# One of two heads of an output projection in three f16 passes, and a scan output returned by scatters

### What does this kernel compute?

```python
x = x + L0(gn(x))            # 5x5 correlation features, a 1x1 convolution, relu
x = x + L1(gn(x))            # below
x = x + L2(gn(x))            # 512 x 512 product and bias
x = x + L3(gn(x))            # 512 x 512 product and bias
# x: (8, 512, 32, 32) float32: 8 images, 512 channels, 1024 tokens. gn: group norm, 32 groups

def L1(x):
    xz = silu(in_proj_w @ x + in_proj_b)              # 1536 x 512
    x_ssm, res, gate = split(xz, 3)
    xf = silu(conv1d(x_ssm, dw_w, 3 taps) + dw_b)
    perm = argsort(mobius score of the token)         # one order of the 1024 tokens for each of 2 heads
    x_h  = xf by head, its tokens gathered by perm
    y_h  = selective_scan(x_h, dt, A, B, C, D)        # 8 states, 256 channels a head
    y_h  = y_h gathered by argsort(perm)              # back to the first order
    y    = y_h * silu(gate) + res
    return silu(out_proj_w @ y + out_proj_b)          # 512 x 512
```

### What does the change do?

For channels of the first head (k of 0 and 1) the output projection takes three f16 passes with weights split once, in the first image, and with `y` split in every image: ScalarE writes the high half (`y_high`), VectorE the low half (`y_low`). Both are scaled by a power of two, found in every image from the largest magnitude of the first head's scan output (`y_largest`, a transpose and a broadcast on TensorE, `y_scale`). The second head (k of 2 and 3) stays fp32, with `y` and its weights scaled alike. The scan output is no longer stored and gathered: each chunk is scattered to DRAM by the inverse rank (`order`, made once in the first image by 16 scatters and two loads), and one load a head brings all of it back. Three of the next input's four loads are issued earlier, ahead of the second head's load.

```diff
         w_corr = sb("w_corr", [P, C], F16)
-        w_out = sb("w_out", [P, KC, C])
+        w_out = sb("w_out", [P, 2, C])
         w_dbc = sb("w_dbc", [P, KC, HEADS * J])
...
+                        eng.dma_start(order[:, h], d_order[h].rearrange("(c p) r -> p c r", p=P)).then_inc(s["order_in"], 16)
+
+                def y_load(h):
+
+                    wait(eng, f"y_out{h}", m, 16 * NT)
+                    eng.dma_start(ytok[h], d_y[h].rearrange("(t p) r -> p t r", p=P)).then_inc(s[f"y_in{h}"], 16)
+
+                def x_load(k):
+
+                    eng.dma_start(X[1 - z][:, k, :], d["x"][bass.ds(m + 1, 1), k * P:(k + 1) * P, :].rearrange("a p n -> (a p) n")).then_inc(s["x_in"], 16)
+
+                y_load(0)
                 if not last:
-
+                    wait(eng, "dh_mm", m, 4 * HEADS)
+                    for k in range(KC - 1):
+                        x_load(k)
                     wait(eng, "y_mm", m, 4 * HEADS)
-                    for k in range(KC):
-                        eng.dma_start(X[1 - z][:, k, :], d["x"][bass.ds(m + 1, 1), k * P:(k + 1) * P, :].rearrange("a p n -> (a p) n")).then_inc(s["x_in"], 16)
+                    x_load(KC - 1)
+                y_load(1)
+                if not last:
                     correlation(m + 1)
                 for k in range(KC):
 
@@ -373,6 +397,8 @@
                     eng.dma_start(d["out"][bass.ds(m, 1), k * P:(k + 1) * P, :].rearrange("a p n -> (a p) n"), X[z][:, k, :]).then_inc(s["x_out"], 16)
 
             correlation(0)
+            wait(eng, "corr_t", 0, 2)
+            eng.dma_start(out_stage, d["woutt"].rearrange("(k p) o -> p k o", p=P)[:, 0:2, :]).then_inc(s["w_in_out"], 16)
             eng.wait_ge(s["p_score"], SCORES)
             for h in range(HEADS):
                 eng.dma_start(d_score[h], score_col[:, NT * h:NT * h + NT]).then_inc(s["score_out"], 16)
@@ -428,6 +454,12 @@
...
+            def order_out(h, tiles):
+
+                for t in tiles:
+                    eng.indirect_dma_start(d_order[h], bass.IndirectOffsetOnAxis(ap=rank[:, h, t:t + 1], axis=0),
+                                           const("token")[:, 2 * t:2 * t + 2].bitcast(I32), None).then_inc(s["order_out"], 16)
 
...
                     for t in range(NT):
                         eng.indirect_dma_start(d_scan[h], bass.IndirectOffsetOnAxis(ap=rank[:, h, t:t + 1], axis=0),
                                                rows4[:, h, t, :], None).then_inc(s[f"scattered{h}"], 16)
+                    if first:
+                        order_out(0, range(5 * h, 5 + 3 * h))
...
-                def gather(h):
-
-                    wait(eng, f"y_out{h}", m, 64)
-                    wait(eng, "y_mm", m, 4 * (h + 1))
+                def y_scatter(h, j):
+
+                    wait(eng, "y_ev", m, 4 * h + j + 1)
                     eng.nop(nofuse=True)
-                    for t in range(NT):
-                        eng.indirect_dma_start(ytok[h][:, t, :], None, d_y[h],
-                                               bass.IndirectOffsetOnAxis(ap=rank[:, h, t:t + 1], axis=0)).then_inc(s[f"y_in{h}{2 * t // NT}"], 16)
+                    for c in (2 * j, 2 * j + 1):
+                        eng.indirect_dma_start(d_y[h], bass.IndirectOffsetOnAxis(ap=order[:, h, c, 0:1], axis=0),
+                                               yscan[:, h, c, :], None).then_inc(s[f"y_out{h}"], 16)
 
                 diagonal(0)
+                if first:
+                    order_out(1, range(NT))
+                    eng.wait_ge(s["order_in"], 16 * HEADS)
+                y_scatter(0, 0)
+                y_scatter(0, 1)
                 diagonal(1)
-                gather(0)
-                gather(1)
+                y_scatter(0, 2)
+                y_scatter(0, 3)
+                for j in range(4):
+                    y_scatter(1, j)
                 if first:
                     rstd(m + 1, 0)
                 if not last:
...
+            def y_high(m, n):
+
+                k, half = gate_order[n]
+                wait(eng, "y_res", m, n + 1)
+                wait(eng, "w_scl", m, 4 * ROUNDS + 4)
+                act(y_pair[:, k, half, 0, :], gate[:, k, half * HALF:(half + 1) * HALF], ACT.Copy, scale=y_bound[:, 2:3]).then_inc(s["y_hi"], 1)
+
...
+            def y_largest(m):
+
+                wait(eng, "y_ev", m, 4)
+                eng.tensor_reduce(y_bound[:, 7:8], yscan[:, 0], AX.XY, ALU.max, apply_absolute_value=True).then_inc(s["w_maxc"], 1)
+
+            def y_scale(m):
+
+                wait(eng, "w_maxt", m, ROUNDS + 1)
+                eng.tensor_reduce(y_bound[0:1, 0:1], bound_row, AX.X, ALU.max).then_inc(s["w_maxr"], 1)
+                wait(eng, "w_maxr", m, 2 * ROUNDS + 1)
+                TS(y_bound[0:1, 1:2], y_bound[0:1, 0:1], 1.0, y_bound[0:1, 6:7], ALU.add, ALU.mult).then_inc(s["w_maxr"], 1)
+                wait(eng, "w_maxr", m, 2 * ROUNDS + 2)
+                TS(y_bound[0:1, 1:2], y_bound[0:1, 1:2], 3e38, None, ALU.min).then_inc(s["w_maxr"], 1)
+                scl, invs = y_bound[:, 2:3].bitcast(I32), y_bound[:, 3:4].bitcast(I32)
+                wait(eng, "w_maxb", m, ROUNDS + 1)
+                eng.tensor_copy(y_bound[:, 2:3], bound_all).then_inc(s["w_scl"], 1)
+                wait(eng, "w_scl", m, 4 * ROUNDS + 1)
+                TS(scl, scl, 0x7F800000, None, ALU.bitwise_and).then_inc(s["w_scl"], 1)
+                wait(eng, "w_scl", m, 4 * ROUNDS + 2)
+                TS(invs, scl, float(14 << 23), float(-(13 << 23)), ALU.max, ALU.add).then_inc(s["w_scl"], 1)
+                wait(eng, "w_scl", m, 4 * ROUNDS + 3)
+                TS(scl, invs, -1.0, float(254 << 23), ALU.mult, ALU.add).then_inc(s["w_scl"], 1)
+                TT(y_bound[:, 4:5], y_bound[:, 3:4], par[:, INV + WI["out"]:INV + WI["out"] + 1], ALU.mult).then_inc(s["w_scl"], 1)
+                wait(eng, "w_scl", m, 4 * ROUNDS + 5)
+
+            def y_low(m, n):
+
+                k, half = gate_order[n]
+                wait(eng, "y_hi", m, n + 1)
+                STT(y_pair[:, k, half, 1, :], gate[:, k, half * HALF:(half + 1) * HALF], y_bound[:, 2:3], y_pair[:, k, half, 0, :],
+                    ALU.mult, ALU.subtract).then_inc(s["y_lo"], 1)
...
+                y_largest(m)
                 scan_states(m, 1)
-
-                def gated(n, k, half):
-
+                y_scale(m)
+
+                def gated(n):
+
+                    k, half = gate_order[n]
                     wait(eng, "yt_mm", m, n + 1)
                     wait(eng, "silu2", m, 8)
                     wait(eng, "in_evac", m, 16 + 2 * k + 2)
                     c = slice(half * HALF, (half + 1) * HALF)
-                    TT(gate[:, k, c], ps[yt_bank[k][half]][:, :], gate[:, k, c], ALU.mult).then_inc(s["y_gate"], 1)
-                    wait(eng, "y_gate", m, n + 1)
-                    TT(gate[:, k, c], gate[:, k, c], res[:, k, c], ALU.add).then_inc(s["y_res"], 1)
-
-                gated(0, 0, 0)
-                gated(1, 0, 1)
-                gated(2, 1, 0)
-                gated(3, 1, 1)
+                    if k < 2:
+                        TT(gate[:, k, c], ps[yt_bank[k][half]][:, :], gate[:, k, c], ALU.mult).then_inc(s["y_gate"], 1)
+                        wait(eng, "y_gate", m, n + 1)
+                        TT(gate[:, k, c], gate[:, k, c], res[:, k, c], ALU.add).then_inc(s["y_res"], 1)
+                    else:
+                        STT(gate[:, k, c], ps[yt_bank[k][half]][:, :], y_bound[:, 2:3], gate[:, k, c],
+                            ALU.mult, ALU.mult).then_inc(s["y_gate"], 1)
+                        wait(eng, "y_gate", m, n + 1)
+                        STT(gate[:, k, c], res[:, k, c], y_bound[:, 2:3], gate[:, k, c],
+                            ALU.mult, ALU.add).then_inc(s["y_res"], 1)
+
+                gated(0)
+                gated(1)
+                y_low(m, 0)
+                gated(2)
+                y_low(m, 1)
+                gated(3)
+                y_low(m, 2)
+                y_low(m, 3)
                 if first:
                     input_stats(m + 1, 1 - z)
-                gated(4, 2, 0)
-                gated(5, 3, 0)
+                gated(4)
+                gated(5)
                 if first:
                     variance(m + 1, 0)
                 elif not last:
                     split(m + 1, 0, 0)
-                gated(6, 2, 1)
-                gated(7, 3, 1)
+                gated(6)
+                gated(7)
                 if first:
                     bias(m + 1, 0)
...
+                eng.transpose(bound_row, y_bound[:, 7:8], ident).then_inc(s["w_maxt"], 1)
                 piece(6)
+                wait(eng, "w_maxr", m, 2 * ROUNDS + 3)
+                mm(bound_all, const("ones")[0:1, :], y_bound[0:1, 1:2], True, True).then_inc(s["w_maxb"], 1)
                 scan_y(1)
...
                 def y_chunk(k, half):
@@ -1794,10 +1924,10 @@
                         wait(eng, "h_st", m, 7 * HEADS)
```

(109 more changed lines are left out.)

23 lines of the change are left out of this document (13 added, 10 removed).

### Where does the old version spend its time?

The page is one execution under the profiler, slowest core; times in us unless marked ns, Lnnn a source line. Parts: engine busy times, 40 slices in busy tenths (PEclk is TensorE's granted clock), DMA queues, the critical chain, the costliest instruction groups (busy, mean ns, idle before and its releaser), DMA issues.

```text
span 1809.0 us, 23720 instructions
## 1 busy us (share of the span) xinstructions
PE 1717.0 (95%) x8573; PEld 951.7 (53%) x8573; DVE 1091.6 (60%) x2122; ACT 862.2 (48%) x1055; POOL 410.0 (23%) x423
## 2 busy tenths in 40 slices
PE   4679999999999999999999999999999999999988
PEld 3255554555545654556545565455554555554643
DVE  6868475555654667545765547555565466752665
ACT  4646245553355544464535643555335553445432
POOL 0303402133023321033110430213202332103220
PEclk9889999999999999999999999999999999999999
DMA  6203410233112231133102341023311222113201
GB/s 221 71 4 104 133 39 24 87 109 114 39 70 86 87 103 27 71 123 126 40 13 80 113 140 39 25 89 108 113 39 70 86 84 100 33 47 99 71 24 47
DMA packets 124055, 140.15 MB, mean 77 GB/s; under 512 B 52243, under 2 KB 101459, under 8 KB 123934
## 3 DMA queue, kind: packets, MB, share of 16 engines
q1 hardware_dynamic: 109886, 103.18, 18.0%
q0 software_dynamic: 12288, 34.68, 5.8%
q10 hardware_dynamic: 1760, 0.71, 0.2%
HBM read 78.52 MB, written 60.01 MB: 77 GB/s over the span
## 4 chain that ended last, share of the span: by engine, by line
PE 73%; DVE 10%; issue 5%; DMA 3%; ACT 3%; POOL 3%; another core or an unknown queue 2%; SPq 0%; DVEq 0%; POOLq 0%; ACTq 0%
PE bank L1503 70%; POOL d_scan L455 2%; DMA rows<-d_scan 1%; DVE bn L881 1%; PE bank L1671 1%; PE bank L1802 1%; DVE gate L1057 1%; DVE gate L1246 1%; PE bank L1729 1%; DVE res L1181 1%; DVE res L1179 1%; DMA d_scan<-rows,rank 1%; ACT res L616 1%; DMA x_even<-in_x 1%
## 5 line engine op out<-in xcount | busy, mean ns | idle before, releaser
L1503 PE MATMUL bank<-buf_a,win_hi 128*128 128x512 f16 x1536 | 460.7, 382 | 10.5 <-DVE buf_a L953 8.1
L1503 PE MATMUL bank<-buf_a,win_lo 128*128 128x512 f16 x768 | 293.1, 382 | 0.3 <-issue 0.3
L1503 PE MATMUL bank<-buf_b,w_hi 128*128 128x512 f16 x960 | 287.5, 381 | 3.0 <-DVE buf_b L953 3.0
L1503 PEld LDWEIGHTS bank<-buf_a,win_hi 128*128 128x128 f16 x1536 | 149.9, 99 | 191.2 <-issue 23.3
L1503 PE MATMUL bank<-gate,w_out 128*128 128x512 f32 x512 | 229.2, 595 | 5.1 <-DVE gate L1248 5.1
L455 POOL DMA_INDIRECT d_scan<-rows,rank x128 | 126.2, 986 | 346.8 <-ACT rows L621 304.1
L1503 PE MATMUL bank<-buf_b,w_lo 128*128 128x512 f16 x480 | 183.2, 382 | 0.0
L1503 PE MATMUL bank<-buf_a,w_hi 128*128 128x512 f16 x576 | 171.3, 379 | 1.4 <-DVE x_odd L1149 1.3
L1503 PEld LDWEIGHTS bank<-gate,w_out 128*128 128x128 f32 x512 | 94.3, 190 | 112.5 <-issue 98.3
L1503 PEld LDWEIGHTS bank<-buf_b,w_hi 128*128 128x128 f16 x960 | 93.9, 99 | 112.6 <-DVE buf_b L953 3.7
L472 POOL DMA_INDIRECT rows<-d_y,rank x128 | 121.6, 950 | 136.0 <-DMA d_y<-buf_b 98.0
(11 more groups left out here) (226 smaller groups left out, 2845.7 us busy)
## 6 DMA issues: line engine op xcount, KB each, us to landing
rows<-d_scan SPq DMA_DIRECT2D x16, 1092.0 KB, 5.6
d_y<-buf_b SPq DMA_DIRECT2D x64, 256.0 KB, 2.1
work<-in_x SPq DMA_DIRECT2D x24, 512.0 KB, 4.6
d_gram<-rows SPq DMA_DIRECT2D x32, 260.0 KB, 2.5
x_even<-in_x SPq DMA_DIRECT2D x16, 512.0 KB
x_odd<-in_x SPq DMA_DIRECT2D x16, 512.0 KB
out_x<-x_even SPq DMA_DIRECT2D x16, 512.0 KB, 2.6
out_x<-x_odd SPq DMA_DIRECT2D x16, 512.0 KB, 2.6
```

The costliest lines, as they stand in the source:

```text
L1503: return eng.matmul(out, lhsT, rhs, start=start, stop=stop, skip_group_check=True, **kw)
```

### How fast was the old version?

| what | before |
|---|---|
| time, median of 3 runs | 1818.74 us (1818.39 to 1825.4) |
| the profiled execution, its time and its span | 1810.85 us, 1809.0 us |
| TensorE (PE) busy, granted clock | 1717.0 us (95%), 0.989 |
| VectorE (DVE) busy | 1091.6 us (60%) |
| ScalarE (ACT) busy | 862.2 us (48%) |
| GpSimd (POOL) busy | 410.0 us (23%) |
| chain that ended last | PE 73%, DVE 10%, issue 5%, DMA 3%, ACT 3%, POOL 3% |
| fp32 output projection, matmuls, busy | 229.2 us in 512 records |

### What was expected?

TensorE was taken to bound the kernel. Each later image ends 1.4 us later, the second head's wait outweighing the saving behind it: seven images about +10 us, the first image 0, giving 1829 us, range 1811 to 1840.

### Did it help?

New time over old: 1.0123, so slower.

| what | before | after |
|---|---|---|
| time, median | 1821.21 us (10 runs, 1812.26 to 1825.40) | 1843.38 us (9 runs, 1838.71 to 1846.04) |
| ratio of the times | | 1.0123, 95% interval 1.0103 to 1.0144 |
| span of the profiled execution | 1809.0 us | 1835.1 us |
| TensorE busy, granted clock | 1717.0 us, 0.989 | 1713.2 us, 0.977 |
| VectorE busy | 1091.6 us | 1150.8 us |

The kernel became slower by 1.2%, 22 us. TensorE's busy time fell by only 3.8 us, although the plain saving of the cheaper products is 28 us (16 products of 0.22 us in eight images). Its mean granted clock fell from 0.989 to 0.977, which makes matmuls longer; how much of the 28 us that took was not isolated.

A forecast was written before the change was run, and what follows sets the result against it.

The forecast's parts named there:

- plain saving: Output projection, sixteen products per image: three f16 passes instead of fp32 save 0.22 us each, 3.5 us per image.
- TensorE sets the time where the change acts: Where the change acts, TensorE was taken to set the time: busy for 95% of the span, working in program order.
- VectorE's extra 6.7 us an image: VectorE, busy for 60% of the span: the bound's reductions and the lower halves were taken to fit into idle time.
- The second head's return: Second head's scan output: back at about 864.6, TensorE there near 860, waiting 4 to 5 us; later images 1.4 us later.
- The first image: First image: weight splits, 16 small scatters and VectorE work against earlier input fetches and cheaper products; 0, within 5 us.
- The direction: Whole kernel: slower by over 0.5%, chance 0.48; within 0.5%, 0.32; faster by over 0.5%, 0.20.

### Why was the prediction wrong?

**The main cause of the measured time.** The change is slower because of how the scan output comes back, not because of the products. With the stores and gathers of before put back and the f16 passes kept, the kernel took 1811.7 us, a ratio of 0.9964 to the kernel before, against 1.0123 for the whole change: the return costs 1.6 points, 29 us. Its largest part is that all of the second head comes in one load that TensorE reaches too early. TensorE stood 24.5 us for it in eight images; with that load cut into two halves, and nothing else changed, the ratio fell from 1.0123 to 1.0036, 16 us. The second part is the 16 scatters that make the inverse rank: without them it fell to 1.0065, 11 us. The two removals were not made together, so that they add up to nearly the 29 us is an observation. The return is not dear by itself: with every product left in fp32 it cost 0.7 points, 13 us. It costs more than twice that beside the faster products, because TensorE then waits 24.5 us for the load and not 6.6.

**What bounds the stretch.** That TensorE sets the time where the change acts held. Before, it is busy for 95% of the span; after, what it lost in waits showed in the end time: with the load in two the waits fell by 12.8 us and the time by 16.

**The plain saving.** The forecast credited 0.22 us a product, 3.5 us an image. The repeat time was right: three passes come every 0.65 us. The saving as a term of the sum was too large: with the f16 passes alone only 6.5 us of 28 arrived, 0.8 us an image. VectorE's extra 6.7 us an image were taken to fit into its idle time, and the clock was left out; that they took the rest was not isolated.

**The second head's return.** The forecast had it back 14.8 us behind the first transposes of the fourth image. It was 13.1 us (11.9 before), as the last scatter landed in 1.5 us and not in 2.5, and the scatters had ended 0.5 us sooner. TensorE came there at 10.2 us, as forecast, and waited 2.9 us, not 4 to 5. What was left out is that the clock may fall behind such a wait: in five of the seven later images the mean granted clock over the next 6.6 us was 0.74, and from there to the next transposes it took 6.5 us and not 5.1 us as in the two where it stayed at 1.00. The forecast was 1.4 us per later image, 10 us in all, and it agrees: the lag, by which TensorE began to transpose an image's scan output later than in the kernel before, grew by 10.0 us over seven images. The agreement is partly luck: the wait was put too long, the clock and most of the loss of the saving were left out, and single images gave from 3.8 us more to 1.1 us less.

**The first image: the step that failed.** It was put at 0, within 5 us: weight splits, 16 small scatters and some VectorE work were set off against the earlier fetch of the next input and the cheaper products, and the scatters that make the inverse rank (the order scatters) had no price of their own. It was 13.2 us: so much later than before did TensorE begin to transpose the first image's scan output, because the scatters stopped another engine. From 149 to 166 us TensorE took about 1.25 us a matmul with nothing to wait for in the profile: 30 matmuls from 150 to 170 us, 98 in the kernel before. Five order scatters behind eight input scatters had made a row of 13 without a pause, and eleven more transfers followed 0.78 us later. Without the order scatters 99 matmuls were back, and the lag was 1.4 us. Scatters of 1092 bytes a row in their place stopped TensorE alike; 128 empty instructions ahead of its program changed nothing; moved to a later place, the row of 16 order scatters stopped ScalarE instead, for some 5.8 us; pauses that cut the row removed both stops with all 16 scatters made. So the scatters added at this place cause the stop, and the unbroken row is what these runs point to, rather than its bytes or TensorE's place. What length of row it takes is not shown: in the last image of the kernel before, a row of 16 input scatters slowed TensorE only at its 16th transfer, for 4 us.

**Why removing the stop alone did not help.** The 16 scatters of 1.27 us, their pauses and the load of the inverse rank take GpSimd's time, and without the stop that came due. With pauses around the order scatters at their first place the ratio stayed at 1.013: TensorE waited 2.6 and 4.8 us for VectorE and 3.6 us for the first head's load, and the lag was 10.2 us. With all of them later and one pause it was 1.013 too: GpSimd's arithmetic step for the second head (`diagonal(1)`) and the bound behind it (the largest magnitude that `y` is scaled by) were late, and TensorE waited 8.6 us for the bound. In the first image the order traffic has two ways to the critical path, and closing one opens the other.

**The margin.** Forecast 1829 us with 1811 to 1840; measured 1843.4. The direction was right, though it was given a chance of only 0.48, and the size too small, by the first image's 13 us, with some 2 us that come from the few runs of before: 1818.7 us in three, 1821.2 in ten.

**What stays open.** What a long row of indirect transfers withholds from another engine is not shown. The Trainium skill, in "Runtime: NRT & Kernel Launch", section on instruction fetch mechanics, says that each engine's sequencer fetches its instructions in blocks through a DMA queue of its own. The profile's page does list two instruction queues, with 75 and 53 packets after and 72 and 49 before, but no row ties one of them to the stop, and moving TensorE's program by 128 instructions did not move it. Nor is it shown why a row of 16 in the last image costs 4 us and the rows of the first image 17. Not tried: rows of 9 to 15 in the first image of the kernel before, and the load in two together with an inverse rank made elsewhere.

### What carries over to other kernels?

An engine that is made faster arrives earlier at its next wait: price the wait from where the engine will then stand, and give a large load that it waits for a semaphore for each part it can begin with. Work added to an engine with room is not free if it lengthens a row of indirect transfers: look in the trace at what the other engines do while it runs. Here groups of at most eight with a wait between them did not stop another engine, but their pauses cost as much. A setup that costs 13 us once in the first image weighs as much as 1.6 us in each of eight.

### What did the runs show of the hardware?

- In all five kernels with 13 indirect transfers in one row from 133 to 151 us and eleven more right behind them (the change, the scatter return with fp32 products, the one with empty instructions, the one with wide scatters, the one with the load in two), TensorE issued 22 to 30 matmuls from 150 to 170 us; in the other six, where no row there is longer than eight, 93 to 101. The instructions that were late had no releaser in the profile ("issue" on TensorE, "remote" on ScalarE).
- A row of 16 indirect transfers stands in the last image of the kernel before. TensorE issued 90 matmuls in its first 19.2 us, and 4 in the next 4 us.
- A scatter of 8 bytes a row costs GpSimd 0.96 us, one of 1024 or 1092 bytes a row mostly 0.96 to 1.02 us: nearly the same.
- A stand of TensorE of 2.9 us was followed by a mean granted clock of 0.74 over the next 6.6 us, one of 3.0 us in another image by 1.00; of the seven later images the clock fell in five.
- VectorE's first step of the scan's factors sometimes began 1.4 us late, with "remote" as its releaser (wait of TensorE behind it 2.26 us in place of 0.90 us): once in five middle images of the kernel before, three times in five after. No run isolated it.
